# First attention of a two-layer transformer kernel: attention output computed features-major from 32-column matmul tiles

## The edit

The masked scores become the moving operand and the values the stationary one, padded to 32 columns per pair of heads, so that the heads' output comes with features on the partitions; four matmuls at a time write four 32-partition strips. The denominators are spread over the 16 partitions of their head by matmuls with ones. The transpose of the output and its ScalarE copy go; max, reciprocal and product now run over 256 elements per partition. The score matmuls of a half go to four banks at once and are masked in one instruction. The state is accumulated over the 8 tiles of a sequence in one PSUM bank. The output bias is added to x before the projection is waited for. TensorE's program is written out for all iterations instead of looping.

```diff
-    b_t, b_qk, b_v, b_s0, b_s1, b_o, b_st, b_c = [core.bank[i] for i in range(8)]
+    b_t, b_qk, b_o, b_st = [core.bank[i] for i in range(4)]
+    b_s = [core.bank[4 + r] for r in range(PR)]
+    s_all = core.psum[:, 4:8, 0:256]
+    b_y, b_v, b_logits, b_counts = b_s[0][:, 256:512], b_s[1][:, 256:512], b_s[2][:, 256:272], b_s[3][:, 256:512]
...
# TensorE
+    def scores(i, q, half):
+        for r in range(PR):
+            rows32 = slice(32 * r, 32 * r + 32)
+            pe.matmul(b_s[r][:, 0:256], phi[rows32, q, 2 + half, :], qm[rows32, q, half, :, :],
+                      start=True, stop=True).then_inc(s_psum, 1)
+    def carried(u, q):
+        for half in range(2):
+            for kind in range(2):
+                at = 256 * kind + P * half
+                for r in range(PR):
+                    rows32 = slice(32 * r, 32 * r + 32)
+                    pe.matmul(b_o[rows32, at:at + P], state[rows32, half, kind, :], phi[rows32, q, half, :], ...)
+    def heads(u, q, half):
+        for odd in range(2):
+            for kind in range(2):
+                at = 256 * kind + P * half
+                for r in range(PR):
+                    mine = vz[:, q, PR * half + r, 32 * odd:32 * odd + 32] if kind == 0 else ones[:, odd, :]
+                    ins = pe.matmul(b_o[32 * r:32 * r + 32, at:at + P], mine, sc[:, half, r, odd, :], ...)
...
# TensorE, order of an iteration after the change
+    transposes of xln and of phi -> turned_psum
+    at_least(pe, s_ready, ...); at_least(pe, v_ready, it - LA)
+    output projection (o_ready, x_chain), logits, scores(half 0), q and k projection,
+    carried, (s_ready 2 * i + 1, x_chain, logits_read), scores(half 1), heads(half 0), state sums,
+    transpose of xr, (s_ready 2 * i + 2), heads(half 1), v projection
+    pipeline(pe, NT, LE, GT, step, loop=False)
...
# VectorE, order of an iteration after the change
+    mask(half 0); x += bias_o; x += projection; logits; variance of x; variance of the next tile;
+    mask(half 1); xln; xr; phi; then
+    at_least(dve, o_psum, i + 1)
+    dve.tensor_scalar(den[:, :], b_o[:, 256:512], DEN_EPS, None, ALU.max).then_inc(o_chain, 1)
+    dve.reciprocal(rec[:, :], den[:, :]).then_inc(o_chain, 1)
+    dve.tensor_tensor(oT[:, q, :, :].rearrange("p k t -> p (k t)"), b_o[:, 0:256], rec[:, :], ALU.mult).then_inc(o_ready, 1)
+    values + bias_v into vz -> v_ready; two products of 64 elements, sums by parity, into state -> st_ready
-    dve.tensor_scalar(den[:, :], ops[:, :, DH], DEN_EPS, None, ALU.max).then_inc(o_chain, 1)
-    dve.reciprocal(rec[:, :], den[:, :]).then_inc(o_chain, 1)
-    dve.tensor_tensor(o[:, q, :]..., ops[:, :, 0:DH], rec[:, :].unsqueeze(2).to_broadcast([P, NH, DH]), ALU.mult).then_inc(o_ready, 1)
-    two scalar_tensor_tensor of 272 elements for the state
```

More of the change, by code:

```diff
@@ L144, in linear_attention @@
         qm = B.sb("a_qm", [P, 2, 2, 2, P])
[L145 to L153, removed]
+        vz = B.sb("a_vz", [P, 2, 2 * PR, 80])
+        ones = B.sb("a_ones", [P, 2, 32])
+        sc = B.sb("a_sc", [P, 2, PR, 2, P])
+        state = B.sb("a_state", [P, KD, 2, 32])
+        den = B.sb("a_den", [P, 256])
+        rec = B.sb("a_rec", [P, 256])
+        oT = B.sb("a_oT", [P, 2, KD, P])
         stats2 = B.sb("a_stats2", [P, 2, 6])
@@ L178, in linear_attention @@
         qm_ready = B.sem("a_qm_ready")
[L179 to L182, removed]
+        s_psum = B.sem("a_s_psum")
         s_ready = B.sem("a_s_ready")
@@ L246, in _ @@
                 pool.memset(core.minus_half[:, :], -0.5).then_inc(made, 1)
-                pool.memset(state[:, :, :], 0.0).then_inc(made, 1)
-                pool.memset(vaug[:, :, :, :], 1.0).then_inc(made, 1)
-                pool.wait_ge(made, 3)
+                pool.memset(vz[:, :, :, 0:64], 0.0).then_inc(made, 1)
+                pool.memset(vz[:, :, :, 64:80], 1.0).then_inc(made, 1)
+                for odd in range(2):
+                    for other in range(2):
+                        ins = pool.memset(ones[:, odd, 16 * other:16 * other + 16], float(odd == other))
+                ins.then_inc(made, 1)
+                pool.wait_ge(made, N_MADE)
                 pool.wait_ge(loaded, 16 * N_LOADS)
@@ L261, in step @@
                         pool.tensor_tensor(rstd[:, par:par + 1], mv[:, par, 1:2], core.minus_half[:, :], ALU.pow).then_inc(ln_rstd, 1)
+                    if live(LA):
+                        i, q = it - LA, (par + LA) % 2
+                        at_least(pool, phi_ready, i + 1)
+                        at_least(pool, s_psum, 8 * (i - 1))
+                        for half in range(2):
+                            ins = pool.tensor_tensor(qm[:, q, half, :, :], phi[:, q, half:half + 1, :].to_broadcast([P, 2, P]),
+                                                     cst[:, C_PARITY:C_PARITY + 2].unsqueeze(2).to_broadcast([P, 2, P]), ALU.mult)
+                        ins.then_inc(qm_ready, 1)
+                    if live(LC):
+                        i, q = it - LC, (par + LC) % 2
+                        at_least(pool, xr_ready, i + 1)
+                        pool.tensor_copy(xn_all[:, i, 0:256], xr[:, q, :]).then_inc(xr_kept, 1)
                     k = it - FROM
@@ L268, in step @@
                         routing.scatter(pool, k)
[L269 to L291, removed]
                 pipeline(pool, NT, LE, GT, step, loop=False)
@@ L347, in _ @@
                 pe.wait_ge(loaded, 16 * N_LOADS)
[L348 to L384, removed]
+                pe.wait_ge(made, N_MADE)
@@ new lines, in scores @@
+                def scores(i, q, half):
[4 more added lines that the diff above has]
+                def carried(u, q):
+                    for half in range(2):
+                        for kind in range(2):
+                            at = 256 * kind + P * half
+                            for r in range(PR):
+                                rows32 = slice(32 * r, 32 * r + 32)
+                                pe.matmul(b_o[rows32, at:at + P], state[rows32, half, kind, :], phi[rows32, q, half, :],
+                                          start=(half == 0 and kind == 0), stop=False, skip_group_check=True)
@@ new lines, in heads @@
+                def heads(u, q, half):
+                    fresh = (u - LB) % 8 == 0 and half == 0
+                    for odd in range(2):
+                        for kind in range(2):
+                            at = 256 * kind + P * half
+                            for r in range(PR):
+                                mine = vz[:, q, PR * half + r, 32 * odd:32 * odd + 32] if kind == 0 else ones[:, odd, :]
+                                ins = pe.matmul(b_o[32 * r:32 * r + 32, at:at + P], mine, sc[:, half, r, odd, :],
+                                                start=(fresh and odd == 0 and kind == 0), stop=(half == 1 and odd == 1),
+                                                skip_group_check=True)
+                    return ins
@@ L386, in step @@
                 def step(it, u, turn, live):
                     par = u % 2
[L388 to L392, removed]
+                    if live(LA) or live(LB):
+                        at_least(pe, turned_ready, it - LA)
                         at_least(pe, xrT_ready, it - LD)
-                        for k in range(KD):
-                            ins = pe.transpose(b_t[:, P * k:P * k + P], xln[:, q, P * k:P * k + P], ident)
-                        ins.then_inc(xlnT_psum, 1)
@@ L397, in step @@
-                    scores(it, par, live, 0)
+                        if live(LA):
+                            i, q = it - LA, (par + LA) % 2
+                            at_least(pe, xln_ready, i + 1)
+                            for k in range(KD):
+                                ins = pe.transpose(b_t[:, P * k:P * k + P], xln[:, q, P * k:P * k + P], ident)
+                        if live(LB):
+                            i, q = it - LB, (par + LB) % 2
+                            at_least(pe, phi_ready, i + 1)
+                            for k in range(KD):
+                                ins = pe.transpose(b_t[:, 256 + P * k:256 + P * k + P], phi[:, q, 2 + k, :], ident)
@@ L400, in step @@
                         at_least(pe, o_ready, i + 1)
-                        at_least(pe, x_chain, 5 * (i - 1) + 1)
+                        at_least(pe, x_chain, 4 * (i - 1) + 1)
                         for k in range(KD):
-                            ins = pe.transpose(b_c[:, P * k:P * k + P], o[:, q, P * k:P * k + P], ident)
-                        ins.then_inc(oT_psum, 1)
-                    scores(it, par, live, 1)
+                            ins = pe.matmul(b_y, oT[:, q, k, :], wo[:, k, :], start=(k == 0), stop=(k == KD - 1))
+                        ins.then_inc(y_psum, 1)
+                    if live(LE):
+                        i = it - LE
+                        at_least(pe, xrT_ready, i + 1)
+                        at_least(pe, logits_read, i)
```

(183 more changed lines are left out.)

108 lines of the change are left out of this document (33 added, 75 removed).

## What the kernel has to compute

```python
def _feature_map(x): return jax.nn.elu(x) + 1.0
q = (x @ Wq.T + bq).reshape(b, t, H, DH).transpose(0, 2, 1, 3)   # k, v alike
q = _feature_map(q); k = _feature_map(k)
kv_cum = jnp.cumsum(jnp.einsum('bhtd,bhte->bhtde', k, v), axis=2)
numerator = jnp.einsum('bhtd,bhtde->bhte', q, kv_cum)
denominator = jnp.einsum('bhtd,bhtd->bht', q, jnp.cumsum(k, axis=2))
out = numerator / jnp.maximum(denominator, EPS)[..., None]
return out.transpose(0, 2, 1, 3).reshape(b, t, d) @ Wo.T + bo
# x = x + attention_a(layernorm(x)); x = x + experts(layernorm(x)); then attention_b and experts again
```

## Where the time went without the edit

| what | value |
|---|---|
| median of 3 runs | 2269.93 us |
| the profiled execution: own time, span | 2287.35 us, 2285.6 us |
| TensorE (PE) busy, share of the span | 2038.3 us, 89% |
| VectorE (DVE) busy, share of the span | 1192.4 us, 52% |
| from 200 to 300 us: PE, DVE, ACT, POOL busy | 95.05, 64.30, 27.01, 32.43 us |
| granted clock from 200 to 300 us | 0.94 |
| from 430 to 460 us: PE busy, granted clock | 24.96 us, 0.83 |

### Profiler output for the unedited kernel

How to read it: one execution, slowest core, us unless ns; L and a number is a source line. 1 busy time by engine, 2 the same in 40 slices (tenths; PEclk the granted TensorE clock), 3 DMA queues, 4 the chain that set the end, 5 groups by cost and what they waited for, 6 DMA issues and landing times. The chain is left out here.

```text
span 2285.6 us, 43030 instructions
## 1 busy us (share of the span) xinstructions
PE 2038.3 (89%) x16520; PEld 1815.9 (79%) x16520; DVE 1192.4 (52%) x3132; ACT 807.0 (35%) x1456; POOL 831.3 (36%) x631
## 2 busy tenths in 40 slices
PE   6999999956999999984999899999984799999998
PEld 4887878746999999984776777776763699999998
DVE  2666666633444444433457557657564444444443
ACT  1232222203555444432232232332321445554443
POOL 1122333344555555540101131131213455555664
PEclk8898999957999999997898899999997899999999
DMA  9400000013444444424000010010001444444442
GB/s 373 176 11 15 29 29 33 28 63 111 122 110 121 124 124 124 107 30 134 1 2 10 10 40 10 15 35 19 23 25 43 120 112 122 110 120 124 124 113 23
DMA packets 108510, 175.28 MB, mean 77 GB/s; under 512 B 13776, under 2 KB 89040, under 8 KB 106320
## 3 DMA queue, kind: packets, MB, share of 16 engines
q1 hardware_dynamic: 79184, 135.32, 17.7%
q0 software_dynamic: 29184, 38.03, 8.7%
HBM read 104.31 MB, written 69.01 MB: 76 GB/s over the span
## 5 line engine op out<-in xcount | busy, mean ns | idle before, releaser
L972 PE MATMUL psum<-g_e_w_high,g_e_hT_high 128*128 128x256 f32 x640 | 182.8, 286 | 8.0 <-DVE g_e_y L1074 4.0
L972 PE MATMUL psum<-f_e_w_high,f_e_hT_high 128*128 128x256 f32 x640 | 182.6, 285 | 8.0 <-DVE f_e_hT_low L1062 4.1
L1001 ACT ACTIVATE f_e_h<-psum,expert_b 128x640 f32<-128x640 f32 x128 | 101.9, 796 | 241.8 <-PE psum L959 241.8
L1001 ACT ACTIVATE g_e_h<-psum,expert_b 128x640 f32<-128x640 f32 x128 | 101.9, 796 | 241.2 <-PE psum L959 241.2
L973 PE MATMUL psum<-g_e_w_low,g_e_hT_high 128*128 128x256 f32 x640 | 179.3, 280 | 0.0
L974 PE MATMUL psum<-g_e_w_high,g_e_hT_low 128*128 128x256 f32 x640 | 179.3, 280 | 0.0
L973 PE MATMUL psum<-f_e_w_low,f_e_hT_high 128*128 128x256 f32 x640 | 179.2, 280 | 0.0
L974 PE MATMUL psum<-f_e_w_high,f_e_hT_low 128*128 128x256 f32 x640 | 179.1, 280 | 0.0
L957 PE MATMUL psum<-f_e_tokT_high,f_e_w_high 128*128 128x320 f32 x512 | 163.0, 318 | 1.5 <-DVE f_e_tokT_low L1032 1.5
L957 PE MATMUL psum<-g_e_tokT_high,g_e_w_high 128*128 128x320 f32 x512 | 162.8, 318 | 1.5 <-issue 1.5
L959 PE MATMUL psum<-f_e_tokT_high,f_e_w_low 128*128 128x320 f32 x512 | 159.0, 311 | 0.0
(11 more groups left out here) (275 smaller groups left out, 5415.9 us busy)
## 6 DMA issues: line engine op xcount, KB each, us to landing
expert_w<-in_w SPq DMA_DIRECT2D x64, 1024.0 KB, 9.2
slots_dram<-a_zero SPq DMA_DIRECT2D x2, 10400.0 KB, 47.3
f_e_tok<-slots_dram SPq DMA_DIRECT2D x16, 650.0 KB, 10.5
g_e_tok<-slots_dram SPq DMA_DIRECT2D x16, 650.0 KB, 10.4
x_tokens_a<-in_x SPq DMA_DIRECT2D x4, 1024.0 KB, 9.8
x_middle<-x_tokens_a SPq DMA_DIRECT2D x8, 512.0 KB, 2.9
x_tokens_b<-x_middle SPq DMA_DIRECT2D x4, 1024.0 KB, 9.1
out<-x_tokens_b SPq DMA_DIRECT2D x8, 512.0 KB, 2.9
```

Of the source, the lines that this page charges most:

```text
L972: pe.matmul(out, high, w2_high[:, v, c, :], start=(c == 0), stop=False)
L1001: act.activation(h[:, c % RING, :].rearrange("p (a b) -> p a b", a=2), psum[:, 2 * (c % 2):2 * (c % 2) + 2, 0:HALF], ACT.Gelu, bias=b1b[:, ...
```

## A guess before measuring

The prediction took a loop through VectorE and TensorE to bound the first attention: 11.5 to 12 us plus 0.5 us routing, about 12.5 us a tile, as before. It forecast 2272 us, range 2225 to 2335 us.

## Measured

The edit saved 1.5% of the run time.

The changed kernel takes 2238.03 us, the median of 4 runs (2231.04 to 2247.74), against 2272.88 us for the kernel before; the ratio is 0.9849, with a 95% interval of 0.9819 to 0.9879. That is 1.5% faster, 34.9 us by the medians, and clear of the noise. The runs of the kernel before spread far more than those of the changed one (2265 to 2357 us over all groups of runs, against 2231 to 2248 us), and without the slow one of its four here, 2346.21 us, its median is 2269.93 us and the gain 31.9 us.

The account below looks back on a forecast made before the run.

Parts of the forecast that it names:

- the last one of the sum: First attention: loop of 11.5 to 12 us plus 0.5 us routing gives about 12.5 us a tile, as before.
- The loop: First attention, heads through maximum, reciprocal, product, output projection, logits and scores to next mask: 11.5 to 12 us a tile.
- The work of the engines: First attention, per tile: TensorE needs roughly 9 to 10 us, VectorE about 9.2 us.
- The strips overlap: Heads of the first attention: if four column strips run side by side, the 64 passes take about 1.9 us.
- The feared 4 us more a tile: Heads: strips in turn or shape-switch stalls; in turn 7.7 us, about 2400 us in all; chance 0.25 for slower by over 2%.
- The reciprocal: VectorE, first attention: growing from 16 to 256 elements, it takes about 1.8 us, 1.5 us more, inside the loop.
- The routing: Routing's VectorE work in the first attention, until now hidden behind TensorE, adds about 0.5 us a tile.

## Afterwards

### Why the prediction was wrong, and what moved the time

**The outcome and its cause.** The kernel became 1.5% faster because the first attention's mean tile went from 14.16 to 12.56 us. The first and larger part is the pace: an undisturbed tile takes 11.56 us instead of 12.46, 27.9 us over 31 intervals. TensorE's work per tile is no longer the limit: before, TensorE is busy in all of the 12.46 us; now it is busy for 9.89 of 11.57 us, and it waits 1.67 us in each tile for VectorE. The second part is time lost above the undisturbed tile, 52.7 us before and 30.9 after in the profiled executions. TensorE at its low clock is in it on both sides: up to the last tile 95 us before and 49 us after were spent at the lower level. How the two parts share the 34.9 us of the medians is less sure, since the profiled run of before was 14.5 us longer than its median; the pace is the part that does not vary. That it is the larger part fits three runs whose granted clock over the whole program is the same, 0.934: two of the kernel before took 2268.97 and 2274.25 us, one of the changed kernel 2236.69 us.

**The step that failed** is the last one of the sum: a loop of 11.5 to 12 us through VectorE and TensorE, plus 0.5 us a tile of routing work that had been hidden, made "about 12.5 us, as before". "As before" was wrong. 12.46 us is one undisturbed tile of the kernel before, and the window quoted beside it, 95 of 100 us busy, looked like a steady state; the mean over all its tiles is 14.16 us, with three intervals of 21.2 to 21.5 us and two at the start of 22.16 and 15.90. A mean of after, with the routing in it, was compared with an undisturbed tile of before. The same sum set against 14.16 us gives about 50 us faster, which is what the two profiles show. The forecast of 2272 us, no change, comes from that step; the time lies in the range of 2225 to 2335 us that was given with it, but it fell by 1.5%.

The 12.5 us came out, 12.56 measured, and partly by luck. The loop is 11.56 us, at the low end of its 11.5 to 12, and the routing 0.5 us a tile, as estimated; the sum of these is 12.1 us. The other 0.4 us are time at the low clock, which the sum did not hold: with filler matmuls in TensorE's wait and the clock full up to 401 us the mean tile was 12.13 us. The work of the engines was forecast well: TensorE at 9 to 10 us a tile (9.89 us busy), VectorE at 9.2 us (9.15 us busy).

**The strips overlap.** The estimate was 1.9 us for the heads, if four column strips work side by side. Eight records start 0.22 us after the eight before, so the 64 take about 1.7 us; 128-column passes on the whole array follow one another by 0.11 us and eight would need 0.89 us, a factor of about four. The feared 4 us more a tile, for strips that work in turn, did not come. The Trainium skill, "TensorEngine Tiling (Array Packing)", section Performance Considerations, gives 4x column tiling for a left-hand free dimension of 32; this trace agrees with its factor of about four.

**The reciprocal.** The estimate of 1.8 us from 8 and 16 elements was right (1.75 measured), and so was its place in the loop. With a constant written in its place (0.29 us), nothing else changed, the tile fell from 11.56 to 10.11 us and the kernel to 2176.79 us. Dividing by 256 denominators per partition instead of 16 therefore gives back more than half of what the tile could have won: 12.46 to 10.11 would be 2.35 us, and 0.90 was kept. The Trainium skill, "VectorE: DVE Perf Modes", section "First, the fixed hardware budget", says that the reciprocal is an iterative divide with a repeat count of 8. The 6.25 ns for each further element here, (1753 - 253) / 240, fits an operation that takes several steps per element, though no run takes it apart; a product of 256 elements takes 0.42 us.

**The routing.** The term was 0.5 us a tile, hidden behind TensorE until now. With TensorE's wait filled by dummy matmuls and the clock full, the routed tiles cost up to 5.8 us for each of three groups of eight, some 17 us over the 31 intervals or 0.5 us a tile. In the kernel before, at full clock, the four routed intervals that end from 294 to 332 us cost 0.7 us together. So the term stands.

**The clock** was not in the sum at all. In the changed kernel the granted clock falls to 0.50 eleven times between 40 and 424 us, each time soon after TensorE has waited for VectorE's values; where the fall meets the 16 projection records, they take 3.0 to 3.8 us instead of 2.05. The length of the wait does not tell the falls apart: six follow the ordinary wait of 1.67 us, most tiles with that wait see no fall, and the longer waits of the routed tiles, up to 2.62 us, are followed by a fall in some tiles and not in others. Filling that wait with 12 dummy records a tile made the kernel 10.1 us faster and left the clock full up to 401 us, so the falls go when the wait is filled. The Trainium skill, "TensorE: Matmul & The Clock Gate", section "HAM oscillation — how this bites in real kernels", warns of gaps in TensorE's work bringing its clock down. The filled wait agrees with it; the low clock of the kernel before from 185 to 202 us, with no gap in TensorE's records, does not, and there the measurement decides.

**The rivals.** The change also moved GpSimd's scatter behind the masked queries and wrote out TensorE's program. Moving the scatter alone, in the kernel before, cut TensorE's waits for these queries, up to 5.0 us where a routing group closes, to a single one of 2.2 us and left the time at 2297.85 against 2298.09 us; moving it back in the changed kernel left that at 2244.06 us, within its spread. Writing out TensorE's program alone left the undisturbed tile at 12.46 us. Neither carries the gain.

**What stays open** is why the kernel before is at the low clock for longer. With TensorE busy throughout, the kernel before with TensorE's program written out was mostly there for over 100 us, and with 12 projection records a tile left out instead it was there for 572 of 615 us and became 174 us slower. That it does not hang on TensorE's waits alone is shown; what in TensorE's work it hangs on, and whether the new form of the heads shortens these stretches, was not isolated. Open is also which part of the change took how much from the tile: the heads, the missing transposes, the wider masks and the new order were not tried one by one, and the run that was to take work from TensorE at the full clock hardly ever had that clock. That TensorE set the pace before is read from its waits, not from such a run.

### What to carry to other kernels

Set a predicted mean against the mean of all tiles of the kernel before, from the first start to the last, and not against an undisturbed one; list the intervals of the stage, and explain every one that is longer. When a layout change spreads a small operand over many lanes, price each operation on it by its own cost per element and ask whether it stands in the loop: here one reciprocal of 256 elements kept 1.45 us of each tile. And read the granted clock of the stage together with the busy share, since work taken from TensorE, or a wait given to it, can move its clock.

### What the runs showed of the hardware that was not expected

Less matmul work made a kernel slower: without 12 of its projection records a tile the old attention ran at a granted clock of 0.50 to 0.60 with TensorE 97 to 100% busy by its records, at 20.03 us a tile instead of 12.46. More matmul work made a kernel faster: 12 records of constants a tile, in a wait of 1.7 to 2.6 us, took the changed kernel from 2238.03 to 2227.92 us. And a loop can hang between the two levels: with its program written out, the old attention ran seven intervals in a row at 20.48 us, with the low clock for about 17 us of each, before it came back to 12.46.
